# Attention scores as three 64-row products per head, two steps issued together

### What does this kernel compute?

```python
def _L0_xattn_ref(x, context, mask, g_norm, Wq, Wkv, null_kv, q_scale, k_scale, Wo, g_out):
    x = stable_layernorm(x, g_norm)
    q = jnp.einsum('bnd,de->bne', x, Wq)
    k, v = jnp.split(jnp.einsum('bmd,de->bme', context, Wkv), 2, axis=-1)
    ...
    q = l2norm(q) * q_scale
    k = l2norm(k) * k_scale
    sim = jnp.einsum('bhid,bhjd->bhij', q, k) * SCALE
    ...
    attn = jax.nn.softmax(sim.astype(jnp.float32), axis=-1).astype(sim.dtype)
    out = jnp.einsum('bhij,bhjd->bhid', attn, v)
    out = jnp.einsum('bne,ed->bnd', out.transpose(0, 2, 1, 3).reshape(b, n, INNER), Wo)
    return stable_layernorm(out, g_out)

x = x + jnp.tanh(g_xattn[0]) * _L0_xattn_ref(_layernorm(x), ctx_768, ...)
x = x + jnp.tanh(g_ffn[0]) * _L0_ffn_ref(_layernorm(x), ...)   # each token through its best expert
```

### Which lines change?

The keys are kept as a high and a low plane (two instead of three), each with the two heads of a pair over the 128 rows; the queries likewise. All three terms of a score are 64-row products, the two heads in turn in the two halves of the rows. A tile's halves need 8 transposes, where a key tile had 12. TensorE issues the scores of two steps, then the values of two steps, then the chores of both; the chores move to other steps, on all engines.

```diff
-        kT = sb("kT", [P, PAIRS, 3, KT * P], F16)
+        kT = sb("kT", [P, PAIRS, 2, KT * P], F16)
...
-                places = ((0, 2, 0, 2), (2, 2, 1, 2), (1, 3, 0, 1)) if n < KT else ((0, 2, 0, 1), (2, 3, 0, 1))
-                for half, to, slot, slots in places:
-                    dst = bank[to][:, :].bitcast(F16)
+                for half in (HIGH, LOW):
                     for pair in range(PAIRS):
-                        at = (pair * slots + slot) * P
-                        last = pe.transpose(dst[:, at:at + P], halves[n % NH][:, pair, half * D:(half + 2) * D],
-                                            ident16[:, :])
+                        last = pe.transpose(turned_half(half)[:, pair, :],
+                                            halves[n % NH][:, half, pair * P:(pair + 1) * P], ident16[:, :])
...
-                for i in range(2):
-                    score(i, 2 * i, slice(0, P), True)
-                for i in range(2):
-                    last = score(i, 1, slice(i * D, (i + 1) * D), False)
+                terms = ((HIGH, HIGH), (HIGH, LOW), (LOW, HIGH))
+                for n, (of_key, of_query) in enumerate(terms):
+                    for i in range(2):
+                        channels = slice(i * D, (i + 1) * D)
+                        last = pe.matmul(pairbank[k % 2][0:r, i * QB:(i + 1) * QB],
+                                         kT[channels, pair, of_key, kt * P:kt * P + r],
+                                         q_now[channels, 2 * pair + of_query, :],
+                                         start=(n == 0), stop=(n == len(terms) - 1))
                 last.then_inc(scores_ready, 1)
...
+            def two_steps(blk, k, nxt):
+
+                for n in nxt:
+                    scores(*n)
+                for kk in (k, k + 1):
+                    values(blk, kk)
+                for kk in (k, k + 1):
+                    finished_pair(blk, kk)
...
             with pe.Fori(0, NQB - 1) as it:
-                for k in range(TURN, STEPS):
-                    step(it, k, (it, k + 1) if k + 1 < STEPS else (it + 1, 0))
-                for k in range(TURN):
-                    step(it + 1, k, (it + 1, k + 1))
+                for k in range(TURN, STEPS, 2):
+                    blk, at = (it, k + 2) if k + 2 < STEPS else (it + 1, 0)
+                    two_steps(it, k, ((blk, at), (blk, at + 1)))
+                for k in range(0, TURN, 2):
+                    two_steps(it + 1, k, ((it + 1, k + 2), (it + 1, k + 3)))
                     behind(it, k)
+                    behind(it, k + 1)
```

More of the change, by code:

```diff
@@ L53, in flamingo_block @@
     EARLY = 3
-    TURN = (PAIRS - 1) * KT
+    TURN = (PAIRS - 1) * KT + 3
     SLOT_TILES = NT + E - 1
@@ L141, in flamingo_block, with queries_of @@
         NH = 3
[L142 to L152, removed]
+        halves = [part(H * D).bitcast(F16).rearrange("p (o n) -> p o n", o=2) for _ in range(NH)]
+        HIGH, LOW = 0, 1
+        def queries_of(t, half):
             block = q_now[:, :, :] if t < TQ else q_later[:, t // TQ - 1, :, :]
-            return block[:, i::2, (t % TQ) * P:(t % TQ + 1) * P]
+            return block[:, half::2, (t % TQ) * P:(t % TQ + 1) * P]
         used[0] = 0
@@ L308, in norm_step, with normalise_step @@
         def norm_step(pair):
-            return 8 if pair == 1 else 3
+            return 6 if pair == 1 else 3
+        def normalise_step(pair):
+            return 8 if pair == 1 else 6
         def projected_outs(half, last=False):
@@ L317, in projected_outs, with turned_half @@
             return bank[3 - half][:, :].rearrange("p (t c) -> p t c", t=2)
+        def turned_half(half):
+            return bank[2 + half][:, 0:PAIRS * P // 2].bitcast(F16).rearrange("p (r n) -> p r n", r=PAIRS)
         def projected_out(j, last=False):
@@ L564, in high_halves @@
                     act.wait_ge(turned16, n - NH + 1)
-                act.activation(halves_of(n, True), unit_of(n), ACT.Copy).then_inc(hi_ready, 1)
+                act.activation(halves[n % NH][:, HIGH, :], unit[n % 2], ACT.Copy).then_inc(hi_ready, 1)
             def centre_x(t):
@@ L576, in keep_turned @@
                 act.wait_ge(turned16, n + 1)
+                high = turned_half(HIGH)
                 if n < KT:
-                    act.activation(kT[:, :, 0:3:2, n * P:(n + 1) * P],
-                                   bank[2][:, :].bitcast(F16).rearrange("p (r o n) -> p r o n", r=PAIRS, o=2), ACT.Copy)
-                    dst, src = kT[:, :, 1, n * P:(n + 1) * P], bank[3]
-                else:
[L582 to L585, removed]
+                    act.activation(kT[:, :, HIGH, n * P:(n + 1) * P], high, ACT.Copy)
+                    act.activation(kT[:, :, LOW, n * P:(n + 1) * P], turned_half(LOW), ACT.Copy).then_inc(kept16a, 1)
+                else:
+                    act.activation(queries_of(n - KT, HIGH), high, ACT.Copy).then_inc(kept16a, 1)
             def exps(blk, k):
@@ L620, in behind @@
             def behind(blk, k):
[L622 to L628, removed]
+                if k in (16, 17):
+                    scale_outputs(blk, range((k - 16) * 2, (k - 16) * 2 + 2))
+                if k in (25, 26):
+                    scale_x1(blk, range((k - 25) * 2, (k - 25) * 2 + 2))
+                if k in (30, 32):
+                    keep_x2T(blk, (k - 30) // 2)
+                if k == 37:
                     gate_exps(blk)
@@ L854, in behind, with finished_pair @@
             def behind(blk, k):
-                if k == 2:
+                if k == 1:
                     denominators(blk, PAIRS - 1, False)
[L858 to L862, removed]
+                if 6 <= k < 6 + TQ:
+                    project_out(blk, k - 6)
+                if k in (27, 29):
+                    turn_x2(blk, (k - 27) // 2)
+                if k == 33:
                     logits(blk)
-                if k == 35:
+                if k == 37:
                     ranks(blk)
+            def finished_pair(blk, k):
+                pair, kt = divmod(k, KT)
+                if pair >= 1 and kt == norm_step(pair):
+                    denominators(blk, pair - 1, pair == 1 and not (isinstance(blk, int) and blk == 0))
             def step(blk, k, nxt):
@@ L869, in step @@
                 values(blk, k)
-                pair, kt = divmod(k, KT)
-                if pair >= 1 and kt == norm_step(pair):
-                    denominators(blk, pair - 1, pair == 1 and not (isinstance(blk, int) and blk == 0))
+                finished_pair(blk, k)
+            def two_steps(blk, k, nxt):
[5 more added lines that the diff above has]
+                    finished_pair(blk, kk)
             def gate_matrix(k):
@@ L922, in _ @@
             pe.wait_ge(kept16b, NT)
-            for k in range(EARLY, TURN):
-                step(0, k, (0, k + 1))
+            scores(0, EARLY + 1)
+            step(0, EARLY, (0, EARLY + 2))
+            for k in range(EARLY + 1, TURN, 2):
+                two_steps(0, k, ((0, k + 2), (0, k + 3)))
                 gate_matrix(k)
@@ L927, in _ @@
             with pe.Fori(0, NQB - 1) as it:
-                for k in range(TURN, STEPS):
-                    step(it, k, (it, k + 1) if k + 1 < STEPS else (it + 1, 0))
-                for k in range(TURN):
-                    step(it + 1, k, (it + 1, k + 1))
-                    behind(it, k)
[L933 to L937, removed]
+                for k in range(TURN, STEPS, 2):
[3 more added lines that the diff above has]
+                    two_steps(it + 1, k, ((it + 1, k + 2), (it + 1, k + 3)))
+                    behind(it, k)
+                    behind(it, k + 1)
+            for k in range(TURN, STEPS, 2):
+                two_steps(NQB - 1, k, ((NQB - 1, k + 2), (NQB - 1, k + 3)) if k + 2 < STEPS else ())
             def project_first_pairs(tiles):
@@ L1124, in low_halves @@
                 dve.wait_ge(hi_ready, n + 1)
-                dve.tensor_tensor(halves_of(n, False), unit_of(n), halves_of(n, True), ALU.subtract
+                dve.tensor_tensor(halves[n % NH][:, LOW, :], unit[n % 2], halves[n % NH][:, HIGH, :], ALU.subtract
                                   ).then_inc(lo_ready, 1)
@@ L1130, in keep_turned @@
                 dve.wait_ge(turned16, n + 1)
-                dve.tensor_copy(queries_of(t, 1),
-                                bank[3][:, 0:PAIRS * P // 2].bitcast(F16).rearrange("p (r n) -> p r n", r=PAIRS)
-                                ).then_inc(kept16b, 1)
+                dve.tensor_copy(queries_of(t, LOW), turned_half(LOW)).then_inc(kept16b, 1)
             dve.wait_ge(s_const, 1)
@@ L1300, in behind @@
                     normalise(blk, PAIRS - 1)
-                if k in (11, 13):
-                    output_stats(blk, (k - 11) // 2)
+                if k in (9, 11):
+                    output_stats(blk, (k - 9) // 2)
+                if k == 12:
+                    output_deviation(blk)
                 if k == 14:
```

(14 more changed lines are left out.)

### Where does the old version spend its time?

The page is one execution under the profiler, slowest core; times in us unless marked ns, Lnnn a source line. Parts: engine busy times, 40 slices in busy tenths (PEclk is TensorE's granted clock), DMA queues, the critical chain, the costliest instruction groups (busy, mean ns, idle before and its releaser), DMA issues.

```text
span 692.0 us, 10091 instructions
## 1 busy us (share of the span) xinstructions
PE 649.8 (94%) x3107; PEld 270.5 (39%) x3108; DVE 465.9 (67%) x736; ACT 402.4 (58%) x532; POOL 179.3 (26%) x196
## 2 busy tenths in 40 slices
PE   5999999999999999999999999999999964899996
PEld 3454553222222332322242232233232233599995
DVE  2888898657876768867847978675886785033332
ACT  1588988665666556556636656655656500456652
POOL 1989995000000034030007003003503012022222
PEclk9999999999999999999999999999999975699999
DMA  8600000000000000010300001200003993423330
GB/s 230 219 2 1 1 0 2 16 1 15 16 0 16 10 7 16 1 75 18 120 15 0 15 15 61 76 0 0 0 0 124 347 328 145 123 83 102 88 89 22
DMA packets 25416, 41.52 MB, mean 60 GB/s; under 512 B 3078, under 2 KB 11495, under 8 KB 25257
## 3 DMA queue, kind: packets, MB, share of 16 engines
q1 hardware_dynamic: 21646, 34.60, 15.7%
q0 software_dynamic: 2384, 6.31, 2.5%
q10 hardware_dynamic: 1354, 0.23, 0.2%
HBM read 20.89 MB, written 18.02 MB: 56 GB/s over the span
## 4 chain that ended last, share of the span: by engine, by line
PE 84%; issue 4%; DVE 3%; POOL 3%; ACT 3%; DMA 2%; SPq 0%; POOLq 0%; DVEq 0%; ACTq 0%
PE bank L803 28%; PE pairbank L783 24%; PE bank L978 6%; PE pairbank L987 5%; PE bank L821 3%; PE pairbank L729 2%; PE pairbank L730 2%; PE bank L758 2%; PE pairbank L739 2%; PE pairbank L740 2%; PE bank L814 2%; DMA region<-in_L_xattn_Wkv 1%; ACT region L594 1%; PE bank L843 1%; PE pairbank L943 1%
## 5 line engine op out<-in xcount | busy, mean ns | idle before, releaser
L594 ACT ACTIVATE region<-pairbank,key_bias,sim_scale 128x1024 f32<-128x1024 f32 (+1 forms) x208 | 250.4, 1204 | 166.9 <-PE pairbank L783 161.4
L1189 DVE TENSOR_TENSOR region<-region 128x1024 f32<-128x1024 f32 (+1 forms) x176 | 216.7, 1231 | 67.5 <-ACT region L594 64.4
L803 PE MATMUL bank<-region,v 128*64 128x512 f32 (+1 forms) x832 | 224.4, 618 | 4.2 <-ACT region L594 3.8
L783 PE MATMUL pairbank<-q_now,kT 128*128 128x512 f16 (+3 forms) x832 | 193.0, 386 | 0.0
L783 PEld LDWEIGHTS pairbank<-q_now,kT 128*128 128x128 f16 (+3 forms) x832 | 46.2, 96 | 234.6 <-issue 223.0
L496 POOL TENSOR_TENSOR st_w<-st_w,minus_half 128x4 f32<-128x4 f32 x4 | 7.1, 1781 | 274.9 <-DVE st_w L1229 274.9
L803 PEld LDWEIGHTS bank<-region,v 128*64 128x64 f32 (+1 forms) x832 | 41.1, 134 | 52.2 <-issue 43.7
L1194 DVE RECIPROCAL region<-bank 128x512 f32<-128x512 f32 x15 | 50.2, 3350 | 0.0
L515 POOL DMA_INDIRECT tokens_by_expert<-rows,slot_i x16 | 21.2, 1328 | 105.9 <-DVE rows L1292 60.9
L978 PE MATMUL bank<-region 128*128 128x128 f32 x368 | 47.6, 285 | 1.2 <-DVE region L1411 0.6
L978 PEld LDWEIGHTS bank<-region 128*128 128x128 f32 x368 | 46.9, 201 | 2.9 <-issue 1.8
(11 more groups left out here) (215 smaller groups left out, 732.1 us busy)
## 6 DMA issues: line engine op xcount, KB each, us to landing
tokens_by_expert<-empty_rows SPq DMA_DIRECT2D x8, 1285.0 KB, 17.8
region<-tokens_by_expert SPq DMA_DIRECT2D x23, 257.0 KB, 2.7
q_now<-q_later SPq DMA_DIRECT2D x12, 256.0 KB, 2.2
rows<-in_x SPq DMA_DIRECT2D x4, 512.0 KB, 9.3
w_first<-in_L_ffn_W SPq DMA_DIRECT2D x1, 2048.0 KB, 13.0
q_later<-in_L_ffn_W SPq DMA_DIRECT2D x1, 2048.0 KB, 7.5
kT<-in_L_ffn_W SPq DMA_DIRECT2D x2, 1024.0 KB, 15.1
q_later<-in_L_ffn_W SPq DMA_DIRECT2D x1, 1024.0 KB, 5.0
```

The costliest lines, as they stand in the source:

```text
L594: act.activation(probs[k % NP][0:r, :], pairbank[k % 2][0:r, :], ACT.Exp, bias=key_bias[0:r, kt:kt + 1], scale=sim_scale[0:r, :]).then_inc ...
L783: return pe.matmul(pairbank[k % 2][0:r, i * QB:(i + 1) * QB], kT[channels, pair, order, kt * P:kt * P + r], q_now[channels, 2 * pair + i, ...
L803: last = pe.matmul(bank[pair % 2][i * D:(i + 1) * D, :], v[0:r, kt, h * D:(h + 1) * D], probs[k % NP][0:r, i * QB:(i + 1) * QB], start=(kt ...
L1189: dve.tensor_tensor(acc[0:r, :], acc[0:r, :], probs[k % NP][0:r, :], ALU.add).then_inc(psum_added, 1)
```

### What were the times without the change?

| what | value |
|---|---|
| time, median of 3 (lowest to highest) | 692.98 us (691.97 to 693.52) |
| the profiled execution: span | 692.0 us |
| PE busy, share of the span | 649.8 us, 94% |
| DVE busy | 465.9 us, 67% |
| ACT busy | 402.4 us, 58% |
| scores, L783: 832 matmuls | 193.0 us busy, 386 ns mean |
| values, L803: 832 matmuls | 224.4 us busy, 618 ns mean |
| exponentials, L594: 208 | 250.4 us busy, 1204 ns mean; idle before 166.9, of which 161.4 for PE L783 |
| adds, L1189: 176 | 216.7 us busy, 1231 ns mean; idle before 67.5, of which 64.4 for ACT L594 |
| reciprocals, L1194: 15 | 50.2 us busy, 3350 ns mean |
| chain that ended last | PE 84%; L803 28%, L783 24% |

### Did it help?

The edit saved 5.2% of the run time.

The changed kernel takes 655.24 us (median of 4 runs, 655.05 to 659.57) against 692.48 us for the kernel before in the same comparison: a ratio of 0.9483, 95% interval 0.9449 to 0.9518. The profiled execution spans 653.3 us, 38.7 us less than the one of before.

The account below looks back on a forecast made before the run. TensorE was taken to bound the attention loop. From 693 us, 40 less in the loop, 3 less for key-stage transposes and 5 given back made 655 us, range 642 to 674.

Parts of the forecast that it names:

- The mechanism: TensorE's attention loop: same work streamed, less time lost around switches between products; two steps 3.35 us instead of 3.74.
- the losses that stay: TensorE loop: about 0.05 us between two steps' scores, 0.10 into values, values 0.91 and 1.01; 40 us less overall.
- what is given back: VectorE loses slack; where its reciprocal, adds and epilogue chores crowd, ScalarE and then scores wait: 5 us over all blocks.
- The 0.06 us that the rows show: TensorE loop: only 0.06 us is lost where denominators follow values in the same shape, 309.50 less 308.59 less 0.85.
- ahead of it: Key stage: fewer transposes save some 3 us more.
- The way to slower that was named: TensorE scores: half-height pairs overlap only singly, so six passes, a step gains 0.45 us, kernel about 780; slower 0.04.

### Why the forecast came out right, and which of its steps did not

The time was forecast as 655 us and measured as 655.2 us. The mechanism was right; two terms of the sum were mis-sized, and their errors, 8 us more gained and 7 us more given back, cancelled. That the total came out within 1 us is luck.

**Main cause: fewer changes of the array's shape.** The loop was bound by TensorE before and is after. The columns to stream are the same, three passes of 0.213 us for the scores of a step and four for the values; what fell is the loss of 0.10 us at every change of shape, between 128-row products, 64-row products and the 64-column products of the values. Two steps had six such changes (3.74 us) and now have two (3.27 us). With the 64-row form alone a step took 1.77 us and the kernel 673.2 us; with the new order alone (the scores of two steps, then the values of two steps) two steps took 3.59 us and the kernel 677.0 us; with both it is 3.27 us and 655.2 us. The Trainium skill, in "TensorEngine Tiling (Array Packing)", Key Properties, says that changing the tiling mode drains TensorE, and changing only the tile does not. The traces agree, with 0.10 us a change, and 0.213 us from pair to pair (nothing lost) where the shape stays.

**The step that was mis-sized first: the losses that stay.** The forecast put two steps at 3.35 us, with 0.05 us between the scores of the two steps and as much between their values, because denominators started 0.91 us after values. Neither loss exists: in the changed kernel two score pairs of different steps start 0.213 us apart and two values follow with nothing lost. The saving is 0.235 us a step and not 0.195, so 48 us and not 40 over 204 steps. The 0.06 us that the rows show from values to denominators was read in the wrong place: it lies in the first float32 product behind the scores, which takes 0.473 us for 0.423, and not between the values and what follows them in the same shape (0.423 us, nothing lost).

**The step that was mis-sized second: what is given back.** The forecast had 5 us for the crowding of VectorE's reciprocal and the epilogue (the chores of the block before). The sign and the place were right, the size was not: 16.8 us are lost in the changed kernel at three spots, against about 4.4 us before (some 1.5 in each of three blocks), so 12.4 us are given back. The cause is the order of two chores, and not a lack of room on the engines. In the kernel before VectorE made the factor for ScalarE's scale_x1, which scales the rows of the block before, and then took the 3.35 us reciprocal; the change's new steps put the reciprocal first. ScalarE, whose next instruction was scale_x1, stood idle for 3.25 us until the factor came, TensorE for 2.04 and 1.25 us, and its clock fell to one half (1.2 GHz for 2.4): the values of two steps took 2.91 us for 1.94. With the reciprocal and its product two steps later the stall and the fall of the clock are gone, and the kernel takes 639.4 us. The order does this only to the faster loop: with the new order of issue and chores but the old score products the reciprocal came first as well, and TensorE was idle for 1.6 us a block at full clock. Nor is it the only source of a stall: with the 64-row form alone and the chores as before, factor first, TensorE was idle for 2.0 us a block. The diff showed both numbers (normalise at key tile 8 of pair 1, which is step 21; the factor moved from step 21 to 22, the reciprocal from 22 to 21): laying the moved chores of one engine in a row would have shown the inversion. (VectorE's busy time in a block of 114 us, 86 us in the forecast, is 85 us by the trace; nothing hangs on it.)

**The sum, by the traces.** 204 x 0.235 = 48 us gained in the loop, 2.1 us ahead of it (the first score starts at 108.0 us for 110.1; the forecast had 3), 1.1 us behind it, less 12.4 us: 38.8 us. The spans differ by 38.7 us.

**The way to slower that was named** was that 64-row pairs overlap only singly. They stream: with both heads' products in one half of the rows the kernel took 776.5 us, close to the 780 us that the forecast gave for that case, so side by side is worth 121 us. The order within a step is free, which the forecast left open: all three products of one head issued ahead of the other's gave 657.2 us, where I had expected 735 to 745.

### What carries over to other kernels?

Count the changes of TensorE's shape in the inner loop and group products of one shape, over several steps if the buffers allow; a product split into half-height pairs loses nothing if both halves of the rows are in use. When a faster engine loop moves chores, write each other engine's chores down in their new order with what waits for each: here one long instruction ahead of a short one that others waited for took back a quarter of the gain. Judge a wait of TensorE also by the clock behind it.

### What did the runs show of the hardware that was not expected?

- TensorE runs 64-row products of the two halves side by side even when three of one half are issued before three of the other: two steps took 3.27 us in either order. The Trainium skill, in "TensorE: Matmul & The Clock Gate", Part 3 (The mechanism), tells of a reorder window that pulls weight loads ahead of matmuls in flight, and also that matmuls are strict first in, first out, in start and end. By strict order these six products would, by my estimate, take five passes; the run shows three, so here the measurement decides against that sentence.
- A semaphore wait between two groups of the same shape cost nothing when its signal had come: 0.213 us from pair to pair over the boundary of two steps.
- The clock fell at some stalls only. In the changed kernel TensorE was idle 2.04 and 1.25 us within 4.1 us, and from 256 to 262 us the clock was 0.72 on average; in the next block it was idle 2.02 and 0.61 us, and the clock was at 0.50 from 360.4 to 366 us, so ahead of the second wait; with the 64-row form alone it was idle 1.78 and 0.24 us at the same spot, and the clock stayed at 1.00.
- It also fell where TensorE was never idle. With all score products in one half of the rows the profile shows it busy throughout 322 to 331.5 us, yet behind sixteen matmuls of 8 columns (1.9 us) the clock was 0.53 (1.2 GHz for nearly all of the stretch), and the values took 3.14 us for 1.94. The same came in the two blocks after it, where the values behind these matmuls took 3.38 and 3.62 us. In the kernel before and in the changed kernel the same matmuls are followed by full clock; what makes the difference is open. TensorE's timeline, and windows, of that kernel:

```profile
324.14 1.95 PE L834 MATMUL bank<-wgate,region 128*128 128x8 f32 x16
326.03 3.20 PE L780 MATMUL pairbank<-q_now,kT 64*128 64x512 f16 x12
329.16 3.14 PE L794 MATMUL bank<-region,v 128*64 128x512 f32 x8
```

```profile
328.00:331.50 3.50, 3.50 (x10) 0.53 0.01 2
```
